# Two uses of a PSUM bank and the order of VectorE's work in a transformer's attention heads

### What does this kernel compute?

```python
x = x + attn0(layernorm(x))      # the change is here
x = x + moe0(layernorm(x))
x = x + attn1(layernorm(x))
x = x + moe1(layernorm(x))

def attn0(x):                    # per batch and head
    q, k, v = x @ W_Q + b_Q, x @ W_K + b_K, x @ W_V + b_V
    q, k = rotary(q), rotary(k)
    scores = where(causal, q @ k.T / sqrt(128), 0)
    max_v = max(abs(scores), axis=-1)
    sgn = sign(scores)
    attn_w = sgn * exp(sgn * scores - max_v)
    attn = attn_w / (sum(abs(attn_w), axis=-1) + 1e-6)
    return (attn @ v) @ W_O + b_O    # summed over the heads
```

### What does the change do?

Score tile 3 moves from bank 2 to bank 4 and score tile 1, the last of a head, from bank 4 to bank 2. The wait for v0 stands only before tile 1. The other waits on a score tile's bank follow: the transposes of the third group wait for tile 3, the values' projection for tile 1. On VectorE the values' addition stands in a function `v_rows`, called after the masked sums of the exponentials and ahead of the reciprocal and the weight products. The high part of the value weights is split later in steps -3 and -2. The rows of the values' bias for the first eight heads are made before the first projection, in banks 2 and 3, and the addition of the output bias to x, 128x1024 in steps -2 and -1, becomes four additions of 128x512 in steps 11 to 14.

```diff
--- before.py
+++ after.py
@@ -290,7 +290,7 @@
         QORDER = (3, 2, 0, 1)
 
 
-        SPOT = {3: (2, 0), 2: (3, 0), 0: (3, 3 * P), 1: (4, 0)}
+        SPOT = {3: (4, 0), 2: (3, 0), 0: (3, 3 * P), 1: (2, 0)}
         TSPOT = {0: (7, 0), 1: (3, P), 3: (3, 0), 2: (4, 2 * P)}
         TGROUP = ((0,), (1, 3), (2,))
 
@@ -322,11 +322,10 @@
             if valid(i + 1, N0):
                 n = i + 1
                 wait(pe, "q_rot", 2 * n + 2)
-                wait(pe, "v0", halves_by(i - 1))
-                if known(n) and n == 0:
-                    pe.wait_ge(sem("bv_rows"), 1)
                 for qi in QORDER:
                     wait(pe, "sgn", of_tile(n, qi))
+                    if qi == 1:
+                        wait(pe, "v0", halves_by(i - 1))
                     bank, col = SPOT[qi]
                     pe.matmul(ps[:, bank, col:col + P * (qi + 1)], q_rot[:, par(1), 0, qi * P:(qi + 1) * P],
                               q_rot[:, par(1), 1, 0:P * (qi + 1)], start=True, stop=True).then_inc(sem("s"), 1)
@@ -350,7 +349,7 @@
                 wait(pe, "z_lo", n)
                 for g, js in enumerate(TGROUP):
                     if g:
-                        wait(pe, "sgn", of_tile(min(n + 2, N0) if known(n) else n + 2, (0, 1)[g - 1]))
+                        wait(pe, "sgn", of_tile(min(n + 2, N0) if known(n) else n + 2, (0, 3)[g - 1]))
                     for j in js:
                         bank, col = TSPOT[j]
                         for qi in range(j, QT):
@@ -363,7 +362,7 @@
                 b = n // H0 if known(n) else batch[0]
                 wait(pe, "wv_lo", n + 2)
                 if valid(i + 1, N0):
-                    wait(pe, "sgn", of_tile(i + 2, 3))
+                    wait(pe, "sgn", of_tile(i + 2, 1))
                 for t2 in range(2):
                     t = 2 * odd() + t2
                     for j in range(3 * DC):
@@ -435,11 +434,28 @@
                 wait(act, "pv", n + 1)
                 wait(act, "o", n)
                 act.activation(z0[0][:, :], ps[:, 7, :], ACT.Copy).then_inc(sem("z_hi"), 1)
+            if not known(i) or i not in (-3, -2):
+                wv_high(act, i)
+
+        def wv_high(act, i):
             if valid(i + 4, N0):
                 n = i + 4
                 wait(act, "wv_ld", 16 * (n + 1))
                 wait(act, "v_ps", i + 2 - odd())
                 act.activation(wv[0][:, slot_of(4), :, odd(), :], wv_raw[:, :, :], ACT.Copy).then_inc(sem("wv_hi"), 1)
+
+        def v_rows(dve, i):
+            if valid(pair_head(i), N0):
+                n = pair_head(i)
+                col = (n % H0 if known(n) else n - batch[0] * H0) * DH0
+                wait(dve, "v_ps", halves_by(i))
+                wait(dve, "pv", i - odd())
+                if known(i) and i in (-2, 2):
+                    dve.wait_ge(sem("bv_rows"), 1 if i < 0 else 2)
+                dve.tensor_tensor(v0[:, slot_of(2 - odd()), 2 * odd():2 * odd() + 2, :],
+                                  ps[:, 2, :].rearrange("p (t d) -> p t d", t=2),
+                                  bv_rows[:, bass.ds(col, 2 * DH0)].unsqueeze(1).broadcast_to([P, 2, 2 * DH0]),
+                                  ALU.add).then_inc(sem("v0"), 1)
 
         def a0_dve(dve, i):
             if valid(i + 2, N0):
@@ -467,6 +483,9 @@
                     dve.scalar_tensor_tensor(out=ex[:, qi, ROW[qi]], in0=sgn[:, par(1), qi, ROW[qi]], scalar=0.0,
                                              in1=ex[:, qi, ROW[qi]], op0=ALU.not_equal, op1=ALU.mult,
                                              accum_out=den[:, qi:qi + 1]).then_inc(sem("den"), 1)
+            v_rows(dve, i)
+            if valid(i + 1, N0):
+                n = i + 1
                 wait(dve, "den", 4 * n + 4)
                 dve.tensor_scalar(dene[:, :], den[:, :], 1e-6, None, ALU.add).then_inc(sem("dene"), 1)
                 wait(dve, "dene", n + 1)
@@ -478,17 +497,6 @@
                 for qi in QORDER:
                     dve.scalar_tensor_tensor(out=w[:, qi, ROW[qi]], in0=ex[:, qi, ROW[qi]], scalar=rden[:, qi:qi + 1],
                                              in1=sgn[:, par(1), qi, ROW[qi]], op0=ALU.mult, op1=ALU.mult).then_inc(sem("w"), 1)
-            if valid(pair_head(i), N0):
-                n = pair_head(i)
-                col = (n % H0 if known(n) else n - batch[0] * H0) * DH0
-                wait(dve, "v_ps", halves_by(i))
-                wait(dve, "pv", i - odd())
-                if known(i) and i in (-2, 2):
-                    dve.wait_ge(sem("bv_rows"), 1 if i < 0 else 2)
-                dve.tensor_tensor(v0[:, slot_of(2 - odd()), 2 * odd():2 * odd() + 2, :],
-                                  ps[:, 2, :].rearrange("p (t d) -> p t d", t=2),
-                                  bv_rows[:, bass.ds(col, 2 * DH0)].unsqueeze(1).broadcast_to([P, 2, 2 * DH0]),
-                                  ALU.add).then_inc(sem("v0"), 1)
             if valid(i, N0):
                 n = i
                 wait(dve, "z_hi", n + 1)
@@ -599,12 +607,12 @@
             if i == -3:
                 ln_pool(pool, 0, (1,))
                 pool.wait_ge(sem("tab0"), 80)
-            if i in (-2, -1):
-                h = i + 2
+            if H0 - 5 <= i < H0 - 1:
+                t = 2 * (i - (H0 - 5))
                 pool.wait_ge(sem("bo_row"), 1)
-                pool.wait_ge(sem("xn"), QT * (h + 1))
-                pool.tensor_tensor(x[:, h * QT:(h + 1) * QT, :], x[:, h * QT:(h + 1) * QT, :],
-                                   bo_row[:, 0, :].unsqueeze(1).broadcast_to([P, QT, D]), ALU.add).then_inc(sem("x_bo0"), 1)
+                pool.wait_ge(sem("xn"), NT)
+                pool.tensor_tensor(x[:, t:t + 2, :], x[:, t:t + 2, :],
+                                   bo_row[:, 0, :].unsqueeze(1).broadcast_to([P, 2, D]), ALU.add).then_inc(sem("x_bo0"), 1)
             if i == N0 - 5:
                 ln_pool(pool, 1, (0,))
                 gw_low(pool, 0)
@@ -638,12 +646,11 @@
                         last = pe.transpose(ps[:, 7, k * D + c * P:k * D + (c + 1) * P],
                                             bo_in[:, k, c:c + 1].broadcast_to([P, P]), ident[:, :])
                 last.then_inc(sem("bo_ps"), 1)
-                bias_rows(pe, 0)
             if i == N0 - 3:
                 pe.wait_ge(sem("q_rot"), 2 * N0)
                 ln_pe(pe, 1, (0,))
             if i == N0 - 2:
-                pe.wait_ge(sem("sgn"), of_tile(N0, 3))
+                pe.wait_ge(sem("sgn"), of_tile(N0, 1))
                 logits(pe, 0, 0)
                 gate(pe, 0, 0)
                 score_turn(pe, 0, 0)
@@ -666,11 +673,13 @@
             if i == -3:
                 ln_act(act, 0, (0,))
                 act.wait_ge(sem("tab0"), 80)
+                bias_rows_act(act, 0)
+                wv_high(act, i)
             if i == -2:
                 ln_act(act, 0, (1,))
                 act.wait_ge(sem("bo_ps"), 1)
                 act.activation(bo_row[:, :, :].rearrange("p k d -> p (k d)"), ps[:, 7, :], ACT.Copy).then_inc(sem("bo_row"), 1)
-                bias_rows_act(act, 0)
+                wv_high(act, i)
             if i == -1:
                 bias_rows_act(act, 1)
             if i == N0 - 3:
@@ -719,7 +728,7 @@
                 ew_high_dve(dve, 4)
             if i in (H0, N0):
                 h = i // H0 - 1
-                dve.wait_ge(sem("x_bo0"), h + 1)
+                dve.wait_ge(sem("x_bo0"), 2 * h + 2)
                 dve.wait_ge(sem("o"), i)
                 for k in range(2):
                     t = QT * h + 2 * k
@@ -734,7 +743,7 @@
                 hid_low(dve, 0, 1)
                 hid_low(dve, 0, 2)
 
-        BV_BANK = (3, 0)
+        BV_BANK = (2, 0)
         routes = {}
 
 
@@ -1894,7 +1903,10 @@
         @block.tensor
         def _(pe):
             ln_pe(pe, 0, (0,))
+            pe.wait_ge(sem("tab0"), 80)
+            bias_rows(pe, 0)
             pe.wait_ge(sem("xT_lo"), DC)
+            pe.wait_ge(sem("bv_rows"), 1)
             a0_steps(pe, a0_pe, a0_at_pe)
             ffn_pe(pe, 0, LOOP_AT)
             a1_pe(pe)
```

### What did one profiled run look like?

The page is one execution under the profiler, slowest core; times in us unless marked ns, Lnnn a source line. Parts: engine busy times, 40 slices in busy tenths (PEclk is TensorE's granted clock), DMA queues, the critical chain, the costliest instruction groups (busy, mean ns, idle before and its releaser), DMA issues.

```text
span 928.2 us, 14655 instructions
## 1 busy us (share of the span) xinstructions
PE 835.1 (90%) x4500; PEld 626.3 (67%) x4500; DVE 650.2 (70%) x1354; ACT 522.8 (56%) x1099; POOL 464.8 (50%) x398
## 2 busy tenths in 40 slices
PE   4498899999999999978799999999999899999997
PEld 3376777777777777756577788773444446888886
DVE  4777788887888888877638675667777833477544
ACT  2577677777777777754354443324555664364342
POOL 2735555555555555442466676632320414566674
PEclk9899999999999999999999999996999999999999
DMA  4312222222422222211276546612242022344442
GB/s 129 102 46 92 92 89 78 83 84 82 138 92 92 91 90 90 75 35 58 69 242 195 169 134 207 234 54 99 71 159 88 5 79 95 121 135 133 150 159 71
DMA packets 57857, 99.97 MB, mean 108 GB/s; under 512 B 8320, under 2 KB 19072, under 8 KB 57792
## 3 DMA queue, kind: packets, MB, share of 16 engines
q1 hardware_dynamic: 57792, 99.17, 32.6%
HBM read 72.67 MB, written 9.57 MB: 89 GB/s over the span
## 4 chain that ended last, share of the span: by engine, by line
PE 72%; issue 10%; DVE 10%; POOL 3%; ACT 2%; DMA 2%; DVEq 0%; SPq 0%; ACTq 0%; POOLq 0%
PE ps L910 9%; PE ps L887 8%; PE ps L896 8%; PE ps L331 8%; PE ps L319 7%; PE ps L383 6%; PE ps L344 4%; PE ps L371 4%; PE ps L358 3%; PE ps L1573 2%; PE ps L1547 2%; PE ps L1460 2%; PE ps L1481 2%; DVE nm L1769 1%; DMA stk_k<-qk_lo 1%
## 5 line engine op out<-in xcount | busy, mean ns | idle before, releaser
L1036 POOL TENSOR_TENSOR ew_lo<-ew_raw,ew_hi 128x768 fp32r<-128x768 f32 x68 | 127.8, 1880 | 67.8 <-ACT ew_hi L1001 40.2
L1052 POOL TENSOR_TENSOR guw<-gu,cwb 128x512 f32<-128x512 f32 x64 | 84.5, 1322 | 101.6 <-issue 72.8
L983 ACT ACTIVATE hid_hi<-guw 128x512 fp32r<-128x512 f32 x68 | 43.0, 632 | 159.0 <-POOL guw L1052 108.1
L1091 DVE TENSOR_TENSOR hid_lo<-guw,hid_hi 128x512 fp32r<-128x512 f32 x68 | 78.6, 1157 | 74.5 <-ACT hid_hi L983 74.4
L331 PE MATMUL ps<-q_rot 128*128 128x512 f32 (+3 forms) x256 | 81.7, 465 | 43.8 <-issue 37.5
L1769 DVE TENSOR_REDUCE nm<-ps 128x1 f32<-128x512 f32 x128 | 81.4, 683 | 29.3 <-PE ps L1481 29.1
L331 PEld LDWEIGHTS ps<-q_rot 128*128 128x128 f32 x256 | 43.3, 200 | 82.0 <-issue 74.3
L1664 ACT ACTIVATE e<-ps 128x512 f32<-128x512 f32 x128 | 68.7, 599 | 41.3 <-PE ps L1573 41.0
L455 DVE TENSOR_TENSOR q_rot<-ps,q_sin 128x512 f32<-128x512 f32 x64 | 44.2, 691 | 62.2 <-issue 31.6
L507 POOL TENSOR_TENSOR q_sin<-q_sw,sin 128x512 f32<-128x512 f32 x64 | 81.3, 1290 | 4.0 <-DMA q_sw<-q_in 4.0
L910 PE MATMUL ps<-ew_hi,hid_hi 128*128 128x256 f32 x272 | 78.3, 288 | 5.0 <-DVE hid_lo L1091 4.4
(11 more groups left out here) (181 smaller groups left out, 2400.8 us busy)
## 6 DMA issues: line engine op xcount, KB each, us to landing
ew_raw<-in_ew SPq DMA_DIRECT2D x68, 384.0 KB, 3.2
q_sw<-q_in SPq DMA_DIRECT2D x128, 128.0 KB, 2.0
cwb<-cw_dram SPq DMA_DIRECT2D x64, 256.0 KB, 3.9
wqk_raw<-in_wqk SPq DMA_DIRECT2D x32, 256.0 KB, 2.8
wv_raw<-in_wv SPq DMA_DIRECT2D x32, 128.0 KB, 2.6
wo_raw<-in_wo SPq DMA_DIRECT2D x32, 128.0 KB, 2.1
qs<-stk_q SPq DMA_DIRECT2D x16, 256.0 KB, 3.7
ks<-stk_k SPq DMA_DIRECT2D x16, 256.0 KB, 4.3
```

The costliest lines, as they stand in the source:

```text
L1036: pool.tensor_tensor(ff[f].ew[1][:, i % EW_SLOTS, :], ew_raw[:, i % RAW_SLOTS, :], fp(ff[f].ew[0][:, i % EW_SLOTS, :]), ALU.subtract).then ...
L1052: pool.tensor_tensor(ff[f].guw[:, i % 2, :], ff[f].gu[:, i % 2, :], ff[f].cwb[:, r % CWB_SLOTS, :], ALU.mult).then_inc(sem("guw"), 1)
L1091: dve.tensor_tensor(ff[f].hid[1][:, i % 2, :], ff[f].guw[:, i % 2, :], fp(ff[f].hid[0][:, i % 2, :]), ALU.subtract).then_inc(sem("hid_lo"), 1)
```

### How fast was the old version?

| what | value |
| --- | --- |
| time, median of 3 runs | 934.64 us (932.82 to 937.41) |
| profiled execution, its own time | 929.88 us |
| span of the profile | 928.2 us |
| PE busy | 835.1 us (90%) |
| DVE busy | 650.2 us (70%) |
| ACT busy | 522.8 us (56%) |
| POOL busy | 464.8 us (50%) |
| mean granted clock of TensorE | 0.98 |

### Did it help?

Faster: a run takes 3.3% less time than it did.

The changed kernel takes 902.06 us (median of 4 runs, 899.52 to 907.62) against 933.73 us for the kernel before (median of 4 runs). The ratio is 0.9671, with a 95% interval of 0.9605 to 0.9738: 31.7 us less, faster. A ratio is taken from the fast executions and is not the quotient of the two medians, so the two can differ by some tenths of a per cent. The forecast was 911 us in a range of 902 to 922, and the time lies inside its lower edge by 0.06 us. The profiled executions have spans of 928.2 and 897.8 us, 30.4 us apart.

A forecast was written before the change was run, and what follows sets the result against it. The prediction took TensorE's head period to bound the first layer's attention, lengthened by a gap ahead of the scores. It took 22.5 us for 30 heads and about 1.5 us at the start from 934.6: 911 us, range 902 to 922.

The forecast's parts named there:

- three terms: Whole kernel: 22.5 us gained over 30 heads, about 1.5 us at the start, no cost for the moved output-bias additions.
- The label "issue": First layer's attention, gap ahead of the scores: the values' addition frees bank 2 for the first score tile; 0.84 and 0.83 us.
- 0.75 us for 30 heads: First layer's attention heads: each of 30 heads gets 0.75 us shorter, 22.5 us together.
- the recurring gap: Scores' waits between 30 and 430 us: about 30 of 42.3 us recur head by head; 9.6 us belong to the start.
- the start gains about 1.5 us: Start of the first layer's attention: scores no longer wait for the bias rows, gaining about 1.5 us.
- the output-bias additions move into idle time and cost nothing: Later heads of the first layer: the additions fit GpSimd's idle time, at a cost of zero.
- TensorE still sets the period, barely: First layer's heads: TensorE's period becomes about 11.3 us, against 11.2 us for the chain from projections to z_lo.
- the next limit: First layer's heads: chain from projections through eviction, exponentials and weights to z_lo takes 22.3 us per two heads, 11.2 each.

### Why was the prediction right, and where its terms were off?

**The main cause of the measured 31.7 us is the removed wait of the scores for the values' addition.** With the banks as before and the addition behind the weight products again, but all else of the change kept, the kernel took 933.30 us against 933.02 for the kernel before, and TensorE's head period was 12.1 us. With either of the two parts alone it took 903.36 us (banks) and 902.27 us (order), against 902.06 for both, at 11.1 us a head. The two parts are two cures for one wait, and in the steady heads they do not add up. The forecast took them together and got the direction and the mechanism right. That the time fell inside its range of 902 to 922 us is luck, by 0.06 us: it said 24 us of gain, and its three terms were all off, as follows.

**The label "issue" hid the releaser, and reading it through was right.** Before, the scores started about 0.1 us behind the end of the values' addition in every head, with a gap that the profile put down to "issue". The gap went away when the addition was moved or its bank was made free, and came back when both were undone.

**The step "0.75 us for 30 heads" was mis-sized: a steady head lost 1.0 us to the wait.** The idle time noted ahead of the scores is 0.83 us, but the profile counts it from the modelled end of a pipelined matmul:

```profile
303.84 0.39 PE L319 MATMUL ps<-xT_lo,wqk_hi 128*128 128x512 f32 x1
305.06 2.40 PE L331 MATMUL ps<-q_rot 128*128 128x512 f32 x8 [0.84 <-issue]
```

This is the kernel before, with the last projection matmul and the first score. Matmuls of this shape start 0.23 us apart at the full granted clock when nothing holds them, so the lost time is 305.06 - 303.84 - 0.23 = 0.99 us. From the first projection to the first score it was 3.86 us before (301.20 to 305.06) and 2.86 us after (286.36 to 289.22). Over the 27 periods between heads 3 and 30 that would be 27 us; 22.4 were measured, since the moved additions took 4.2 back. That this is so near the forecast's 22.5 us is chance: too small a gap and a cost left out made up for each other. The forecast also read about 30 us of waits ahead of the scores, outside the start, as the recurring gap. It is 32.7 us, of which 25 waits of 0.8 to 0.9 us make 20.9, and five longer ones, of 1.4 to 3.8 us, the rest.

**The step "the start gains about 1.5 us" was wrong: it was 11.5 us up to the third head's scores.** The first head's scores did start 1.7 us sooner, about as said, though the projections ahead of them ended at a granted clock of 0.50 (24.5 to 27.9 us). But in the kernel before, the first head's four weight products took 6.79 us in place of 1.94, and the values' addition and the second head's scores stood behind them; the forecast set that idle time of 9.6 us aside as part of the start. The runs divide the 11.5 us: the third head's scores start at 59.85 before, at 56.48 with only the output-bias additions moved, at 53.95 with the whole new start but neither banks nor order changed, and at 48.32 with all. So the moved additions give 3.4, the rest of the new start 2.5, and the two cures of the wait 5.6. Here, unlike in the steady heads, both cures count: with the banks alone those scores start at 50.79, with the order alone at 51.05. With neither, the second head's scores wait 5.8 us, the longest such wait; with one they still wait 2.7 or 2.0 us, with both not at all.

**A part of that wait's price is TensorE's clock.** In the kernel before it had stood idle since about 37 us when its granted clock fell to 0.50 at 40.7 us, and it had 1.00 again from 50.9 us on. From the second head's first score to the third head's it took 13.3 us (46.53 to 59.85), against 12.1 in steady heads and 11.4 in the changed kernel, whose clock stood at 1.00 there. With only the additions moved, and with the whole new start but the wait kept, the clock fell at the same place (0.50 from 41.6 to 48.4 and from 37.1 to 44.0 us), and that period was 13.3 and 13.1 us. The forecast had no term for this.

**The step "the output-bias additions move into idle time and cost nothing" was wrong.** GpSimd was idle there, but VectorE was not. Where an addition stands close to the weight products these take 3.45 to 3.72 us in place of 1.94. Without the additions four heads were 4.2 us shorter together, and the kernel took 896.02 us against 902.06. Their move, by itself, is worth nothing: made alone in the kernel before, it took 935.73 us against 935.56.

**What stretches the weight products is that VectorE's instruction waits for a whole instruction of GpSimd.** This is the first product of the start in the kernel before:

```profile
39.04 2.58 DVE L479 SCALAR_TENSOR_TENSOR w<-ex,rden,sgn 128x512 f32<-128x512 f32 x1
```

GpSimd's addition ran from 38.73 to 41.07, and the product ended 0.55 us behind it, at 41.62; alone it takes 0.75 us. The other three products then alternate with GpSimd's next instructions, each ending 0.15 to 0.41 us behind one of them. The values' addition, with one input in PSUM and one in SBUF, takes 0.68 us whether GpSimd's wv_lo runs beside it or not; the products have both tensor inputs in SBUF. By the Trainium skill's page "SBUF — State Buffer", section "Who interferes with whom", a VectorE instruction with two SBUF inputs contends with a GpSimd instruction that reads SBUF, and one with at most one, outside the 2-port modes (in which it takes the ports that the two engines share), does not. The traces agree: 6.79 against 1.94 us for the four products, 0.68 us in both cases for the values' addition.

**That had a side gain that the forecast lacked, but no weight that the times show.** With the values' addition ahead of the weights, wv_lo (the low part of the value weights, on GpSimd) falls beside it and not beside the products, which take 1.94 us a head in place of 2.42. With the addition put back behind them they took 2.1 us in most heads, at the same period of 11.1 us and, within the intervals, the same time of the kernel: VectorE does not set the period there.

**The step "TensorE still sets the period, barely" held.** In the steady heads TensorE waits for nothing at 11.1 us a head. That is less than the 11.2 us at which the forecast put the next limit, the chain through VectorE up to z_lo (the low part of a head's result), so that limit was put too high. The slack is thin all the same: TensorE waits for z_lo 8 times, 9.8 us together, in one head of the start, in two that meet the additions, and in the last ones. At the last scores the gain stood at 37.2 us, at the last z_lo at 33.3.

**The forecast had no term for the stages behind the heads, and the traces show a loss there.** A further 2.9 us are missing at the end of the changed kernel's profiled execution. Near 705 us a VectorE copy of 128x16 elements took 4.16 us, in place of 0.61 before, while GpSimd ran three instructions back to back; TensorE waited 2.1 us for its result, and its granted clock was 0.50 for 6.8 us from 707.2 on. Of the other traces, that with the new order and the old banks has the same wait (4.17 us), those with the new banks and the old order, and without the additions, do not (0.65 and 0.64 us). How often it falls so was not tried.

### What carries over to other kernels?

When TensorE waits once per iteration of a pipeline, look for the last instruction of another engine that frees its bank, even where the profile says "issue", and size the wait by the starts of the matmuls on both sides of it. Then either make the bank free or move that instruction forward: one of the two may be all that the steady iterations need. A wait at the start of the pipeline can cost more than its length, as the granted clock fell during the 9.6 us of this one. Before moving work into the idle time of GpSimd, look at what VectorE does at that moment: if both read SBUF with VectorE's two inputs there, the idle time is not free.

### What did the runs show that was not expected?

Two engines that are both back to back can hand SBUF to each other instruction by instruction, as the weight products show: at the start of the kernel before, four weight products took 6.79 us, and GpSimd's wqk_lo among them 1.71 us in place of 1.27. Even the smallest instruction is held up: the addition of 1e-6 to 128x4 elements (`dene`) takes 0.17 us alone and 0.44 us where wv_lo runs beside it, and ends with it, at 288.43 against 288.41. It has a single tensor input, in SBUF; in which mode it ran no trace shows. And the turns are not always taken one by one: the copy of 128x16 elements near 705 us in the changed kernel started at 703.48 and ended at 707.64, at the end of the third of GpSimd's instructions (704.08, 705.85, 707.61). Taking the output-bias additions out of the start and putting them elsewhere left the kernel at the same time, 935.73 against 935.56 us.
